# Bias matmuls laid ahead of the wait for their operand, four instead of one, in a fused eight-core image block

## Chip, cores and metric

The kernel runs on the 8 cores of one Trainium2 chip; every core computes 4 of 32 images and nothing is exchanged between cores. The metric is the device time of the slowest core in microseconds.

## What is computed

The reference is a chain of six layers over x of shape (32, 32, 32, 64): 1024 tokens of 64 features per image. The change lies in the first two of them:

```python
# L0: shifted window attention, then a feed-forward
x = x + out                                             # x1 below
h2 = _ln(x, ln2_g, ln2_b)
h2 = jax.nn.gelu(h2 @ fc1_w + fc1_b) @ fc2_w + fc2_b    # 64 -> 256 -> 64
x = x + h2                                              # x2 below
# L1: gate with a sum over the rows
left = pair @ W_left + b_left + (pair @ W_eq + b_eq)
right = pair @ W_right + b_right
gate = jax.nn.sigmoid(pair @ W_gate + b_gate)
out = left * jnp.sum(right, axis=2, keepdims=True) * gate
x = _layer_norm(out @ W_out + b_out + pair, ln_scale, ln_bias)
```

Behind them stand an attention over the tokens of an image, a mixture of experts that pools tokens, a second attention with projections, and a routed layer of experts.

## The kernel before

An image (TOK = 1024 tokens) lies in SBUF as 8 tiles (NT) of 128 tokens by 64 features, so one operation on "an image" is 128 partitions by 512 elements, and one PSUM bank holds that. There are eight banks. Each engine walks a list of steps written out by hand (ORDER); a step is `stage: name image number`, and steps of several images and of two stages are interleaved in it. Semaphores keep the order between engines. A step that must wait holds up everything that stands behind it on its engine.

Weights are stored as a sum of two f16 halves (`wa`, `wb`) and biases as two f16 rows in `bias`, whose other rows are zero. A bias enters a product as a matmul of its own: `ones16` (ones in two rows) against the bias row repeated 8 times, 512 columns wide, with start=True, so that it overwrites the bank. The products of the image's 8 tiles are then added to it.

The steps around the change, for image n, on TensorE (PE), ScalarE (ACT), VectorE (DVE) and GpSimd (POOL):

- `wide n 4` to `wide n 7`: first feed-forward in four quarters, 512 columns each (L856, L857), in turn into banks fb+1, fb, fb+1, fb. ACT makes gelu of every quarter twice (L656: f32 and f16, semaphore `gelued`), DVE their difference (L559, `gl_cut`).
- `wide n 8`: PE waits until the fourth difference is there (`gl_cut`), lays the bias of fc2 in bank fb+1 (L862, 1 matmul) and adds 48 products of 64 columns (L868). For image 0 there is also a wait for the weights' halves (`pairs_cut`). "fc2 n" below is this place.
- `wide n 9`: DVE makes x2 (L565), ACT its f16 half (L116), POOL the rest (L124), and x2b (L691).
- `gate n 0`: PE turns x2 (L138), DVE copies it out (L149, `cut1_xT`).
- `gate n 1`: PE waits for that copy, lays the bias of the right product in bank gb+1 (L370) and adds 16 products (L374, L375). ACT makes its f16 half rh (L665), DVE rl (L573). "right n" below is this place. L370 is also the bias of the left and gate products, in steps 2 and 3.
- `gate n 3` and `gate n 4`: the gate product waits for rl; then the row sums (L894, L896).

The waits of the two places in the code before:

```python
            if step == 8:
                pe.wait_ge(gl_cut, piece_count(n, 4, 3))
```

```python
            if step == 1:
                pe.wait_ge(cx["xT"], n + 1)
                ins = natural_bank(nc, net, bank(gb + 1), xT, "right")
```

Of the kernel before, what the change touches and what calls it, by code (L numbers as in the profile page):

```python
# [13 lines left out]
P = 128  # L14
# [4 lines left out]
NT = TOK // P  # L19
# [34 lines left out]
BIASES = {name: slice(C * j, C * j + C) for j, name in enumerate(("left", "gatel", "right", "fc2"))}  # L54
# [11 lines left out]
def over(ap, n):  # L66

    return ap.unsqueeze(1).to_broadcast([ap.shape[0], n, ap.shape[1]])
# [65 lines left out]
def turn(nc, ln, n1, w, bank, ident16):  # L134

    nc.tensor.wait_ge(ln["pair"], n1)
    for g in range(NT):
        last = nc.tensor.transpose(bank[:, g * P:(g + 1) * P], w["hl"][:, g, 0:2 * C], ident16)  # L138
    last.then_inc(ln["turned"], 1)
# [222 lines left out]
    return nc.tensor.matmul(out, xT[:, g * P:(g + 1) * P], net.wb[:, c], start=False, stop=True)  # L362


def natural_bank(nc, net, out, xT, name):

    c = COLS[name]
    n = c.stop - c.start
    if name in BIASES:
        nc.tensor.matmul(out[:, 0:NT * n], net.ones16[:, 0:P], over(net.bias[:, BIASES[name]], NT), start=True,  # L370
                         stop=False, skip_group_check=True)
    for g in range(NT):
        tile, x = out[:, n * g:n * g + n], xT[:, g * P:(g + 1) * P]
        nc.tensor.matmul(tile, x, net.wa[:, c], start=name not in BIASES, stop=False, skip_group_check=True)  # L374
        last = nc.tensor.matmul(tile, x, net.wb[:, c], start=False, stop=True, skip_group_check=True)  # L375
    return last
# [8 lines left out]
def stage_blocks(net):  # L385

    nc, sem = net.nc, net.sem
# [18 lines left out]
    bank, bank16 = net.bank, net.bank16  # L406
    wb, fb, gb = WINDOW_BANKS, WIDE_BANKS, GATE_BANKS
# [3 lines left out]
    qk_ready, high_taken, low_taken, laid, mask_laid = (sem("bl_" + s) for s in (  # L411
        "qk_projected", "high_taken", "low_taken", "laid", "mask_laid"))
# [5 lines left out]
    projected, hid_ready, gelued, gl_cut, ffn_out = (sem("bl_" + s) for s in (  # L418
        "projected", "hid_ready", "gelued", "gl_cut", "ffn_out"))
# [16 lines left out]
    def first(n):  # L436

        return n == 0
# [11 lines left out]
    def quarter(q):  # L450

        return q // 2, slice(512 * (q % 2), 512 * (q % 2) + 512)
# [284 lines left out]
    def tensor(pe):  # L737
# [94 lines left out]
        def merge(n, step):  # L832
            if step == 0:
                turn_from_windows(nc, co, n + 1, wa, bank16(wb + 3), net.perm16[:, 1])
            if step == 1:
                pe.wait_ge(co["xT"], n + 1)
                ins = natural_bank(nc, net, bank(wb + 2), wa["xT"], "proj")
                ins.then_inc(projected, 1)

        def wide(n, step):  # L840
            if step == 3:

                pe.wait_ge(ln1["xT"], min(n + LAG + 1, B))
                turn(nc, ln2, n + 1, ww, bank16(fb), net.ident16)
            if 4 <= step < 8:
                a, tok = quarter(step - 4)
                if step == 4:
                    pe.wait_ge(ln2["xT"], n + 1)
                    if not first(n):
                        pe.wait_ge(cx["normed"], n)  # L850
                if step >= 6:
                    pe.wait_ge(gelued, piece_count(n, 4, step - 6))
                c = slice(COLS["fc1"].start + P * a, COLS["fc1"].start + P * a + P)

                out = bank(fb + (step + 1) % 2)
                nc.tensor.matmul(out, net.wa[:, c], ww["xT"][:, tok], start=True, stop=False)  # L856
                nc.tensor.matmul(out, net.wb[:, c], ww["xT"][:, tok], start=False, stop=True).then_inc(hid_ready, 1)  # L857
            if step == 8:
                pe.wait_ge(gl_cut, piece_count(n, 4, 3))
                if first(n):  # L860
                    pe.wait_ge(net.pairs_cut, 2)
                nc.tensor.matmul(bank(fb + 1), net.ones16[:, 0:P], over(net.bias[:, BIASES["fc2"]], NT),  # L862
                                 start=True, stop=False, skip_group_check=True)
                for g in range(NT):
                    out, tok = bank(fb + 1)[:, C * g:C * g + C], slice(P * g, P * g + P)
                    for a in range(2):
                        for part, weight in ((glh, net.fc2h), (glh, net.fc2l), (gll, net.fc2h)):
                            ins = nc.tensor.matmul(out, part[:, a, tok], weight[:, a], start=False, stop=False,  # L868
                                                   skip_group_check=True)
                ins.then_inc(ffn_out, 1)  # L870

        def gate(n, step):
            xT = wg["xT"]
            if step == 0:
                if first(n):
                    pe.wait_ge(net.weights_cut, len(FED))
                else:
                    pe.wait_ge(stored["y"], n)
                turn(nc, cx, n + 1, wg, bank16(gb), net.ident16)
            if step == 1:  # L880
                pe.wait_ge(cx["xT"], n + 1)
                ins = natural_bank(nc, net, bank(gb + 1), xT, "right")
                ins.then_inc(r_ready, 1)
            if step == 2:
                ins = natural_bank(nc, net, bank(gb), xT, "left")
                ins.then_inc(left_ready, 1)
            if step == 3:
                pe.wait_ge(rl_taken, n + 1)
                ins = natural_bank(nc, net, bank(gb + 1), xT, "gatel")
                ins.then_inc(gate_ready, 1)  # L890
            if step == 4:

                pe.wait_ge(tanhed, n + 1)
                nc.tensor.matmul(bank(gb + 1), net.same16, rh[:].rearrange("p g c -> p (g c)"),  # L894
                                 start=True, stop=False)
                ins = nc.tensor.matmul(bank(gb + 1), net.same16, rl[:].rearrange("p g c -> p (g c)"),  # L896
                                       start=False, stop=True)
                ins.then_inc(rowsummed, 1)
            if step == 7:
                turn(nc, cu, n + 1, wg, bank16(gb + 1), net.ident16)  # L900
            if step == 8:
                pe.wait_ge(cu["xT"], n + 1)
                ins = natural_bank(nc, net, bank(gb), xT, "out")
                ins.then_inc(outed, 1)

        return {"norm": norm, "score": score, "shift": shift, "turn": turn_p, "weigh": weigh, "merge": merge,
                "wide": wide, "gate": gate}

    return {"sync": sync, "vector": vector, "scalar": scalar, "gpsimd": gpsimd, "tensor": tensor}


def piece_count(n, per, k):

    return per * n + k + 1
# [1732 lines left out]
```

## Time and profile before

| | us |
|---|---|
| median of 3 runs | 426.76 |
| lowest and highest of them | 426.06, 427.79 |
| the profiled execution | 429.87 |
| span of its slowest core, core 1 | 427.7 |
| span of its fastest core, core 5 | 417.1 |
| TensorE busy on core 1 | 311.1 (73%) |

The profiled execution is a run of its own, 3.1 us above the median. Its time is 2.2 us more than the span of its slowest core. The steps of the change run from about 80 to 172 us after the span's start. A granted clock of 1.00 in the rows is 2.4 GHz, and 0.50 is 1.2 GHz. PE's rows are pipelined: the distance between two starts is what a matmul takes of the engine, while its duration holds the way through the array too.

### The profile page before, as it was taken

The page shows a single profiled execution, that of the slowest core. Times are in us where ns is not written, and L with a number is a line of the kernel's source. Part 1 is how long each engine was busy: PE and PEld are TensorE (multiplying, and loading weights), DVE is VectorE, ACT ScalarE, POOL GpSimd, SP SyncE. Part 2 cuts the span into 40 slices and gives each one's busy share as a digit, 9 for nine tenths or more (in the row PEclk, how much of TensorE's full clock was granted, in tenths as well). Part 3 has the DMA queues.
Part 4 walks back from the last instruction along what each step waited for, and adds up shares of the span by engine and source line. Part 5 has one row for each costly group of instructions (what it writes and reads, how often), then busy time and mean ns, then how long its engine had stood idle before and what let it go on. Part 6 is the DMA issues. An engine that isn't in the chain of part 4 may idle for free.

```text
span 427.7 us, 10485 instructions; the slowest of 8 cores (417.1 to 427.7 us)
## 1 busy us (share of the span) xinstructions
PE 311.1 (73%) x4328; PEld 215.8 (50%) x4328; DVE 335.4 (78%) x601; ACT 285.4 (67%) x479; POOL 245.0 (57%) x189
## 2 busy tenths in 40 slices
PE   0447698697684758799858864769978998977661
PEld 0323455364562625377545563338867766974210
DVE  3579756868638569879977998797799998778893
ACT  1354658958547279759774942645959778885994
POOL 8445223162745953659970023314578688986796
PEclk9999969889858799899998995689999999999997
DMA  8824323210010011101010010000100000000011
GB/s 169 174 53 103 94 62 97 54 51 2 8 46 1 2 26 25 43 10 26 2 27 2 1 28 14 12 12 3 28 14 14 2 8 10 4 2 2 0 51 49
DMA packets 8649, 14.16 MB, mean 33 GB/s; under 512 B 2516, under 2 KB 3865, under 8 KB 8602
## 3 DMA queue, kind: packets, MB, share of 16 engines
q1 hardware_dynamic: 6008, 8.09, 7.6%
q10 hardware_dynamic: 2594, 5.41, 5.0%
q8 instruction: 34, 0.56, 0.6%
q14 instruction: 13, 0.11, 0.1%
HBM read 7.33 MB, written 1.05 MB: 20 GB/s over the span
## 4 chain that ended last, share of the span: by engine, by line
PE 32%; DVE 28%; ACT 16%; POOL 9%; issue 6%; DMA 3%; SPq 2%; ACTq 1%; POOLq 0%; DVEq 0%
ACT f_mixed_s L2002 5%; DVE a_nmax L1623 5%; DVE a_exl L1030 4%; POOL work_rstd L103 3%; POOL work_hl L124 2%; DVE work_xc L84 2%; PE banks L1760 2%; DMA su_fc<-in_fc_dram 2%; DVE work_xT L149 2%; DVE work_sum L78 2%; PE banks L138 2%; PE banks L826 2%; PE banks L1787 2%; PE banks L1789 2%; ACT bl_gel L656 2%
## 5 line engine op out<-in xcount | busy, mean ns | idle before, releaser
L103 POOL TENSOR_TENSOR work_rstd<-work_ss,nhalf 128x8 f32<-128x8 f32 x28 | 51.0, 1823 | 71.9 <-DVE work_ss L97 71.9
L1695 POOL TENSOR_TENSOR a_prl<-a_pr,a_prh 128x896 f16<-128x896 f32 x32 | 61.2, 1930 | 33.0 <-ACT a_prh L1675 32.9
L1623 DVE TENSOR_REDUCE a_nmax<-banks 128x1 f16<-128x1024 f32 x32 | 39.1, 1223 | 4.5 <-PE banks L1760 3.8
L1670 ACT ACTIVATE a_pr<-banks 128x1024 f32<-128x1024 f32 x32 | 32.2, 1019 | 13.7 <-PE banks L1789 12.7
L1030 DVE TENSOR_TENSOR a_exl<-a_ex,a_exh 128x1024 f16<-128x1024 f32 x28 | 36.8, 1338 | 3.1 <-ACT a_exh L1070 3.1
L124 POOL TENSOR_TENSOR work_hl<-work_xn,work_hl 128x504 f16<-128x504 f32 (+1 forms) x18 | 20.9, 1159 | 23.6 <-ACT work_hl L116 23.6
L1787 PE MATMUL banks<-a_qx,a_kh 128*128 128x128 f16 x256 | 31.9, 222 | 2.1 <-DVE a_qm L1627 2.1
L1789 PE MATMUL banks<-a_qm,a_kl 128*128 128x128 f16 x256 | 31.9, 222 | 0.0
L1063 ACT ACTIVATE a_ex<-banks,shift 128x1024 f32<-128x1024 f32 x28 | 30.3, 1107 | 1.2 <-PE banks L1120 0.9
L1675 ACT ACTIVATE a_prh<-a_pr 128x896 f16<-128x896 f32 x32 | 29.6, 948 | 0.5
L91 ACT ACTIVATE work_sq<-work_xc 128x512 f32<-128x512 f32 x28 | 17.6, 627 | 17.8 <-DVE work_xc L84 17.7
L1119 PE MATMUL banks<-work_xT 128*128 128x512 f16 x64 | 26.1, 409 | 4.1 <-ACT a_ex L1063 4.1
L138 PE MATMUL banks<-half_consts,work_hl 128*128 128x128 f16 x224 | 20.4, 247 | 11.3 <-POOL work_hl L124 8.3
L1787 PEld LDWEIGHTS banks<-a_qx,a_kh 128*128 128x128 f16 x256 | 25.3, 100 | 5.7 <-DVE a_qm L1627 4.4
L2002 ACT ACTIVATE f_mixed_s<-banks,f_gates 128x64 f32<-128x64 f32 x128 | 27.0, 500 | 0.9 <-PE banks L362 0.9
L1789 PEld LDWEIGHTS banks<-a_qm,a_kl 128*128 128x128 f16 x256 | 25.5, 100 | 1.1
L1120 PE MATMUL banks<-work_xT,a_xTb 128*128 128x512 f16 x64 | 26.0, 406 | 0.0
L138 PEld LDWEIGHTS banks<-half_consts,work_hl 128*128 128x128 f16 x224 | 16.2, 111 | 17.9 <-issue 11.8
L1152 PE MATMUL banks<-work_hl,a_exh 128*128 128x65 f16 x224 | 22.6, 196 | 3.2 <-DVE a_exl L1030 3.2
L110 POOL TENSOR_TENSOR work_xn<-work_xc,work_rstd 128x512 f32<-128x512 f32 x22 | 23.7, 1077 | 1.6
L1807 PE MATMUL banks<-a_vl,a_prh 128*128 128x65 f16 x224 | 24.0, 192 | 0.0
L1806 PE MATMUL banks<-a_vh,a_prh 128*128 128x65 f16 x224 | 24.0, 195 | 0.0
(270 smaller groups left out, 1167.8 us busy)
## 6 DMA issues: line engine op xcount, KB each, us to landing
staged<-in_experts_dram ACTq DMA_DIRECT2D x8, 256.0 KB, 3.9
staged<-in_experts_dram ACTq DMA_DIRECT2D x4, 512.0 KB, 3.6
bl_km<-qk_high SPq DMA_DIRECT2D x32, 32.0 KB, 2.0
a_xTb<-work_xT SPq DMA_DIRECT2D x8, 128.0 KB, 2.3
out_dram<-tokens SPq DMA_DIRECT2D x4, 256.0 KB, 2.1
bl_qg<-qk_high SPq DMA_DIRECT2D x12, 64.0 KB, 2.0
tokens<-in_x_dram SPq DMA_DIRECT2D x2, 256.0 KB, 6.8
tokens<-in_x_dram ACTq DMA_DIRECT2D x2, 256.0 KB, 10.3
```

Source lines behind the costliest of these rows:

```text
L103: nc.gpsimd.tensor_tensor(w["rstd"], w["ss"], nhalf, ALU.pow).then_inc(ln["rstd"], 1)
L124: engine.tensor_tensor(w["hl"][:, :, low:low + n], x[:, :, 0:n], w["hl"][:, :, high:high + n], ALU.subtract).then_inc(ln["pair"], 1)
L138: last = nc.tensor.transpose(bank[:, g * P:(g + 1) * P], w["hl"][:, g, 0:2 * C], ident16)
L1030: nc.vector.tensor_tensor(exl[:, k], exps(at), exh[:, k], ALU.subtract).then_inc(low, 1)
L1063: nc.scalar.activation(exps(at), ps_s[:, m % 2], ACT.Exp, bias=shift[:]).then_inc(exped, 1)
L1623: nc.vector.tensor_reduce(nmax[:, g, C:C + 1], ps_a, AX.X, ALU.max, negate=True).then_inc(maxed, 1)
L1670: nc.scalar.activation(pr[:, g % RING], ps_s[:, g % 2], ACT.Exp).then_inc(exped, 1)
L1675: nc.scalar.activation(prh[:, g % RING], pr[:, g % RING, 0:P * SPLIT], ACT.Copy).then_inc(high, 1)
L1695: nc.gpsimd.tensor_tensor(prl[:, r], pr[:, r, 0:P * SPLIT], prh[:, r], ALU.subtract).then_inc(low, 1)
L1787: nc.tensor.matmul(out, kh[h][:, keys], qx[h][:, queries], start=True, stop=False, skip_group_check=True)
L1789: last = nc.tensor.matmul(out, kl[h][:, keys], qm[h][:, queries], start=False, stop=True, skip_group_check=True)
L2002: ins = nc.scalar.activation(mixed_s[:, h, e, g // 2], ps_e[:, g % BANKS, C * e:C * e + C], ACT.Identity, scale=gates[q][h][:, g, e:e + 1])
```

## The change

In both places the bias goes to its bank ahead of the wait, and it is laid four times with start=True (the last one stands; three more matmuls of 512 columns per place). The fc2 bias now waits for the third quarter's gelu, which is the last reader of bank fb+1, and the products wait for the fourth difference as before. The right bias has no wait of its own. With 4 images there are 8 places, and 24 more matmuls per core.

```diff
+def lay_bias(nc, net, out, name):
+
+    nc.tensor.matmul(out, net.ones16[:, 0:P], over(net.bias[:, BIASES[name]], NT), start=True, stop=False,
+                     skip_group_check=True)
+
+
-def natural_bank(nc, net, out, xT, name):
+def natural_bank(nc, net, out, xT, name, laid=False):
 
     c = COLS[name]
     n = c.stop - c.start
-    if name in BIASES:
-        nc.tensor.matmul(out[:, 0:NT * n], net.ones16[:, 0:P], over(net.bias[:, BIASES[name]], NT), start=True,
-                         stop=False, skip_group_check=True)
+    if name in BIASES and not laid:
+        lay_bias(nc, net, out, name)
...
             if step == 8:
-                pe.wait_ge(gl_cut, piece_count(n, 4, 3))
                 if first(n):
                     pe.wait_ge(net.pairs_cut, 2)
-                nc.tensor.matmul(bank(fb + 1), net.ones16[:, 0:P], over(net.bias[:, BIASES["fc2"]], NT),
-                                 start=True, stop=False, skip_group_check=True)
+                pe.wait_ge(gelued, piece_count(n, 4, 2))
+                for _ in range(4):
+                    lay_bias(nc, net, bank(fb + 1), "fc2")
+                pe.wait_ge(gl_cut, piece_count(n, 4, 3))
...
             if step == 1:
+                for _ in range(4):
+                    lay_bias(nc, net, bank(gb + 1), "right")
                 pe.wait_ge(cx["xT"], n + 1)
-                ins = natural_bank(nc, net, bank(gb + 1), xT, "right")
+                ins = natural_bank(nc, net, bank(gb + 1), xT, "right", laid=True)
```

On PE at fc2 0 the program before reads as follows (L795 is the shift of a score bank, the bias is the row from `bias`, and what a row waits for stands in brackets).

```order
L375 MATMUL banks<-wb,work_xT 128x64
L795 MATMUL banks<-bl_top,half_consts 128x512 [waits bl_maxed]
L862 MATMUL banks<-bias,ones_55 128x512 [waits pairs_cut,bl_gl_cut]
L868 MATMUL banks<-fc2h,bl_glh 128x64
L868 MATMUL banks<-fc2l,bl_glh 128x64
```

The changed program at the same place; its lines lie five or six further down, and the bias is L367.

```order
L380 MATMUL banks<-wb,work_xT 128x64
L800 MATMUL banks<-bl_top,half_consts 128x512 [waits bl_maxed]
L367 MATMUL banks<-bias,ones_55 128x512 [waits bl_gelued,pairs_cut]
L367 MATMUL banks<-bias,ones_55 128x512 x3
L874 MATMUL banks<-fc2h,bl_glh 128x64 [waits bl_gl_cut]
```

The wait for `bl_gl_cut` has moved from the bias to the first product. On PE at right 1 before (L807 turns attention weights of image 3, L138 turns x2 of image 1):

```order
L807 MATMUL banks<-idents,bl_att 128x128 x3
L138 MATMUL banks<-half_consts,work_hl 128x128 [waits cut1_pair,y_ready]
L138 MATMUL banks<-half_consts,work_hl 128x128 x7
L370 MATMUL banks<-bias,ones_55 128x512 [waits cut1_xT]
L374 MATMUL banks<-wa,work_xT 128x64
```

And in the changed program:

```order
L812 MATMUL banks<-idents,bl_att 128x128 x3
L138 MATMUL banks<-half_consts,work_hl 128x128 [waits cut1_pair,y_ready]
L138 MATMUL banks<-half_consts,work_hl 128x128 x7
L367 MATMUL banks<-bias,ones_55 128x512 x4
L379 MATMUL banks<-wa,work_xT 128x64 [waits cut1_xT]
```

Four biases now stand between the turn and the wait for its copy. Nothing else changes its place on any engine.

## Rows read from the trace of the kernel before

**Rows 1.** The page: span, TensorE's granted clock in tenths over 40 slices.

```profile
span 427.7 us, 10485 instructions; the slowest of 8 cores (417.1 to 427.7 us)
...
PEclk9999969889858799899998995689999999999997
```

**Rows 2.** Spans and mean granted clock of two cores.

```profile
core 1: 427.7 us, clock 0.905
...
core 3: 425.0 us, clock 0.921
```

**Rows 3.** Waits of PE, 60 to 185 us, core 1: total, times, longest.

```profile
PE banks L862 <- DVE bl_gll L559: 6.5, 3, 4.7
...
PE banks L370 <- DVE work_xT L149: 1.6, 2, 0.8
```

**Rows 4.** Timeline of PE at fc2, core 1: start, duration; idle before, releaser.

```profile
81.68 0.39 PE L795 MATMUL banks<-bl_top,half_consts 128*128 128x512 f16 x1 [0.22 <-DVE bl_top L524]
82.28 0.39 PE L862 MATMUL banks<-bias,ones 128*128 128x512 f16 x1 [0.21 <-DVE bl_gll L559]
82.50 0.19 PE L868 MATMUL banks<-fc2h,bl_glh 128*128 128x64 f16 x1
...
108.13 0.39 PE L862 MATMUL banks<-bias,ones 128*128 128x512 f16 x1 [1.56 <-DVE bl_gll L559]
...
138.48 0.61 PE L862 MATMUL banks<-bias,ones 128*128 128x512 f16 x1 [4.70 <-DVE bl_gll L559]
138.88 0.26 PE L868 MATMUL banks<-fc2h,bl_glh 128*128 128x64 f16 x1
...
163.05 0.38 PE L862 MATMUL banks<-bias,ones 128*128 128x512 f16 x1
```

**Rows 5.** Timeline of PE at right 0 to right 3, core 1.

```profile
89.39 0.61 PE L370 MATMUL banks<-bias,ones 128*128 128x512 f16 x1
...
114.09 0.39 PE L370 MATMUL banks<-bias,ones 128*128 128x512 f16 x1 [0.79 <-DVE work_xT L149]
...
146.57 0.61 PE L370 MATMUL banks<-bias,ones 128*128 128x512 f16 x1
...
170.05 0.39 PE L370 MATMUL banks<-bias,ones 128*128 128x512 f16 x1 [0.79 <-DVE work_xT L149]
```

**Rows 6.** Chain of work in order of time, core 1: start, us, what.

```profile
148.07 0.61 ACT bl_rh L665
...
152.95 1.65 POOL work_rstd L103
```

**Rows 7.** Timeline of ACT, core 1, third quarter's gelu and x2.

```profile
133.97 0.68 ACT L656 ACTIVATE bl_glh<-banks,hid_bias 128x512 f16<-128x512 f32 x1
...
142.41 0.63 ACT L116 ACTIVATE work_hl<-bl_x 128x512 f16<-128x512 f32 x1 [5.56 <-DVE bl_x L565]
```

**Rows 8.** Timeline of POOL, core 1, at 142 us.

```profile
142.49 1.26 POOL L733 TENSOR_TENSOR tokens<-bl_scaled_y,rows 128x512 f32<-128x512 f32 x1
```

**Rows 9.** Timeline of DVE, core 1, at x2 of image 3.

```profile
165.38 0.68 DVE L565 SCALAR_TENSOR_TENSOR bl_x<-banks,bl_x 128x512 f32<-128x512 f32 x1
```

**Rows 10.** Busy time by stretch, core 1; the number behind POOL is the clock.

```profile
108.13:138.48 30.35, 21.05 (x255) 15.58 (x255) 18.53 (x35) 18.32 (x28) 18.83 (x15) 0.72 0.07 19
111.20:114.60 3.40, 1.75 (x23) 1.28 (x24) 2.52 (x4) 2.40 (x4) 3.21 (x3) 1.00 0.00 0
114.60:131.60 17.00, 15.54 (x152) 11.50 (x148) 6.75 (x16) 10.65 (x17) 10.50 (x9) 0.50 0.11 33
86.20:96.60 10.40, 10.40 (x143) 6.93 (x142) 6.16 (x10) 5.55 (x11) 6.01 (x5) 0.84 0.15 52
```

**Rows 11.** The stretch from fc2 1 to fc2 2, core 0.

```profile
105.28:131.37 26.09, 14.82 (x255) 10.77 (x255) 17.65 (x35) 18.20 (x28) 18.73 (x15) 0.98 0.07 22
```

**Rows 12.** The same, core 4.

```profile
103.48:131.93 28.45, 18.46 (x255) 13.68 (x255) 17.64 (x35) 18.31 (x28) 18.71 (x15) 0.82 0.07 20
```

**Rows 13.** The same, core 6.

```profile
109.70:135.79 26.09, 16.10 (x254) 11.99 (x255) 17.64 (x35) 18.37 (x28) 18.72 (x15) 0.93 0.08 22
```

## Prediction

> **What bounds the kernel now.** The page comes first: a span of 427.7 us, and a granted clock that drops to five or six tenths in slices around 60, 115 and 265 us and is near full elsewhere [rows 1]. The time before is that of the slowest core, and cores differ: core 1 ends at 427.7 us with a mean clock of 0.905, core 3 at 425.0 us with 0.921 [rows 2]. All cores do the same work, so a good part of the spread must come from the clock, and the forecast has to be one for the slowest of eight.
>
> Then the waits of PE in the stretch of the change. PE waits 6.5 us for the fourth gelu difference ahead of L862, 4.7 of it once, and 1.6 us for the turned x2 ahead of L370 [rows 3]. Those waits are the only room for the added matmuls. The timeline says where: there is a wait of 0.21 us at fc2 0, 1.56 at fc2 1, 4.70 at fc2 2 and none at fc2 3 [rows 4]; at the right products none for images 0 and 2 and 0.79 us for images 1 and 3 [rows 5].
>
> Last, the clock by stretch. From the bias of fc2 1 to that of fc2 2 the same 255 matmuls take core 0 26.09 us at a mean clock of 0.98 [rows 11]; core 6 also takes 26.09 at 0.93 [rows 13]; core 4 takes 28.45 at 0.82 [rows 12] and core 1 30.35 at 0.72 [rows 10]. So one short fall in this stretch costs nothing, a longer one 2.4 us, and the long one of core 1 4.3 us. On core 1 PE was busy for 1.75 us of the 3.4 ahead of the fall, by durations that count the way through the array; then it ran 17 us at 1.2 GHz [rows 10]. The thin stretch ahead of the fall is the one that holds the wait of right 1.
>
> **The change part by part.** A bias costs the distance to the next start: 82.28 to 82.50 is 0.22 us at 2.4 GHz, and 138.48 to 138.88 is 0.40 at 1.2 GHz [rows 4]. Three more cost 0.65 or 1.2 us, four cost 0.87 or 1.6 to 1.7. Where the wait is long enough all four are covered, and the one that used to follow the wait leaves the path: minus 0.22. No DMA and no work of another engine is added, and each place keeps its readers.
>
> - fc2 0: the instruction ahead starts at 81.68 and leaves PE at about 81.90. Four biases end at 82.77, where the products used to start at 82.50: +0.3.
> - right 0: no wait, and PE is busy for all of the 10.40 us from 86.2 to 96.6 [rows 10], so the three pass to what follows. The clock is low there at first, but a low stretch lasts a time and not a number of matmuls, so the work that is pushed past its end runs fast: +0.7, with bounds of 0.65 and 1.2.
> - fc2 1: 1.56 us of wait cover 0.87: −0.2.
> - right 1: 0.79 us of wait, and a little more by starts than by durations, cover about 0.87: −0.2. If the clock is already low, it is +0.4.
> - fc2 2: the bias may go when the third gelu ends (133.97 + 0.68 = 134.65 [rows 7]) and is long done at 138.48. The products start 0.4 earlier, but ACT's half of x2, which ends at 143.04 [rows 7], is used by POOL only after L733 at 143.75 [rows 8]: 0.7 us of slack, so 0.
> - right 2: no wait, clock low. ACT's rh follows at 148.07, and through DVE and POOL's power at 152.95 it is on the chain [rows 6]. The three cost 1.2 there if all of it stays at 1.2 GHz, 0.65 at 2.4: +1.0.
> - fc2 3: no wait, +0.65 on PE. x2 stands at 165.38 directly behind other DVE work, without a wait [rows 9]; 48 products of 0.03 us from 163.27 on end about 0.5 us before it. So +0.1.
> - right 3: −0.2 at best, behind a busy ACT; I take 0.
>
> The sum is 0.3 + 0.7 − 0.2 − 0.2 + 0 + 1.0 + 0.1 + 0 = +1.7 us at an unchanged clock. Its bounds: all at 2.4 GHz and fc2 3 hidden gives 0.3 + 0.65 − 0.2 − 0.2 + 0.65 − 0.2 = +1.0; fc2 0, right 0 and right 2 all at 1.2 GHz and fc2 3 in full gives 1.2 + 1.2 − 0.2 − 0.2 + 1.2 + 0.65 = +3.9, and 3.3 if fc2 0 pays 0.65.
>
> **The clock.** At right 1 the wait turns from 0.79 us of nothing into 0.87 us of columns, in a stretch where PE was barely half busy before the fall. At fc2 1, 1.56 us of wait are more than half filled too. If this keeps the clock at 2.4 GHz up to fc2 2, a core like core 1 gains 4.3 us, one like core 4 gains 2.4, ones like 0 and 6 nothing. In the profiled execution that would be 427.7 + 1.7 − 4.3 = 425.1 for core 1, and core 3 would become the slowest, at 425.0 [rows 2] + 1.7 = 426.7: a gain of only 1.0 on the maximum. The median of the timed runs is 3.1 below the profiled execution, so its slowest core is not always one with the long fall. I take half of core 1's saving, −2.1, as what the maximum sees. At fc2 2 the biases fill 0.87 of 4.70 us; I count nothing for it, since what runs faster there ends in POOL's slack anyway.
>
> The Trainium skill (TensorE: Matmul & The Clock Gate, "Why this matters for your kernels") ties a fall of the clock to one long idle gap between bursts of matmuls. By that rule the waits at fc2 1 and right 1 are too short to matter, only fc2 2 qualifies, and four biases leave most of its gap; the clock would be as before and the time 426.8 + 1.7 = 428.5. The trace stands against it here: no wait on core 1 near 114.6 is that long, and the clock fell. It remains a rival, below.
>
> **The rivals.** Likeliest: costs and the avoided fall nearly cancel, 426.76 + 1.7 − 2.1 = 426.4 us, within 425 to 428.
>
> More gain: the slowest core in most runs is one with the long fall, and it loses it entirely: 426.8 + 1.7 − 4.3 = 424.2. For it: the long fall is the largest single item in the profile. Against: core 3 is only 2.7 us behind core 1 and has no such fall to lose.
>
> No effect on the clock: the fall is decided by other gaps. 428.5. For it: 1.75 us of work were not enough before, and the biases add only 0.65 net. This is also what the page's rule gives.
>
> Nothing on the path: the three biases at right 0 and right 2 vanish in slack elsewhere and the clock stays as it is, 426.8. Against: PE without a gap for 10.4 us.
>
> Slower: PE meets the biases of right 0, right 2 and fc2 0 at 1.2 GHz and pays 3.3 us, with no fall avoided: 430.1. It decides once the cost at these three places exceeds 2.1 us with the clock else unchanged. For it: at right 0 and right 2 the clock was low on core 1. Against: a low stretch ends by time, and the rest is repaid at 2.4 GHz.
>
> **How the numbers follow.** 0.5% is 2.1 us, about what a measurement of this kernel can tell from no change. Chances: near cancel 0.43, more gain 0.24, no effect on the clock 0.17, nothing on the path 0.05, slower 0.11. The gain case is faster (0.24) with 0.04 from the edge of the first; of the 428.5 case a quarter lies past 428.9, and with the slower case that gives 0.15. That leaves 0.57 for within 0.5%. The range, from a little under the gain case to short of the slower one, is 423.4 to 429.3; the likeliest case's own is 425 to 428.
>
> **What would show it.** On every core the stretch from fc2 1 to fc2 2 should be near 26 us, none at 28 or 30, with a clock above 0.9. The products of fc2 0 start 0.3 later behind the last bias; right 0 follows at +0.7 or more; at fc2 1 and right 1 the first product, not the bias, has the wait in front, shortened to about 0.7 and near 0. At fc2 2 PE still shows a gap of about 3 us and the products still run at 1.2 GHz on most cores. The prediction is wrong if falls around right 1 still last ten us or more, if fc2 0 to fc2 1 grows by over 2 us on most cores, or if the clock holds through fc2 2 and the time drops below 424.

## The result, and the profile after

Over 20 timed runs each the changed kernel takes 427.72 us (median, 425.32 to 437.46) and the one before 425.34 (422.43 to 430.56). The ratio is 1.0047, with a 95% interval of 1.0026 to 1.0067: 0.5% slower, 2.0 us with an interval of 1.1 to 2.8. The medians differ by 2.4 us, but times are compared by ratios, which leave out executions in a slower state of the chip, such as that of 437.46 us (the profiled executions of the kernel before, 429.87 us, and of e6_fill2, 429.35, were slow ones too). Against my 426.4 us, counted from a median of three runs of 426.76, the time is inside the stated range, but the direction is wrong: I forecast 0.4 us faster.

The page of the changed kernel, slowest core, has 9 tenths of clock in the slice around 120 us, where [rows 1] has 5; lower ones stand around 80 us (6, where [rows 1] has 8) and around 143 us (6).

```profile
span 424.5 us, 10533 instructions; the slowest of 8 cores (418.5 to 424.5 us)
...
PEclk9999969699998689899999965589999999999997
```

Its spans of two cores (as [rows 2]): core 1 is a fast one here, so which core is slow is not a property of the core.

```profile
core 1: 419.2 us, clock 0.920
...
core 7: 424.5 us, clock 0.917
```

From the first product of fc2 1 to the first of fc2 2, busy time by engine and the clock behind POOL, core 7 and core 1. This answers to [rows 10] to [rows 13], which run from bias to bias and showed 26.1 to 30.4 us. All eight cores now take 25.85 to 25.88.

```profile
108.59:134.46 25.87, 16.21 (x261) 11.19 (x261) 17.66 (x35) 18.22 (x28) 18.71 (x15) 1.00 0.08 23
```

```profile
105.88:131.74 25.86, 16.22 (x261) 11.21 (x261) 17.67 (x35) 18.19 (x28) 18.70 (x15) 0.98 0.08 23
```

So the forecast on the clock came true in this stretch, and yet the kernel is slower. The timeline of PE on core 1 shows the places as [rows 4] and [rows 5] did; columns are start, duration, and in brackets the idle time before.

```profile
80.06 0.39 PE L800 MATMUL banks<-bl_top,half_consts 128*128 128x512 f16 x1
80.28 1.03 PE L367 MATMUL banks<-bias,ones 128*128 128x512 f16 x4
81.15 0.19 PE L874 MATMUL banks<-fc2h,bl_glh 128*128 128x64 f16 x1
...
104.17 1.03 PE L367 MATMUL banks<-bias,ones 128*128 128x512 f16 x4
105.88 0.20 PE L874 MATMUL banks<-fc2h,bl_glh 128*128 128x64 f16 x1 [0.69 <-DVE bl_gll L564]
...
110.68 1.03 PE L367 MATMUL banks<-bias,ones 128*128 128x512 f16 x4
111.62 0.20 PE L379 MATMUL banks<-wa,work_xT 128*128 128x64 f16 x1
...
128.22 1.04 PE L367 MATMUL banks<-bias,ones 128*128 128x512 f16 x4 [0.73 <-ACT bl_glh L661]
131.74 0.23 PE L874 MATMUL banks<-fc2h,bl_glh 128*128 128x64 f16 x1 [2.48 <-DVE bl_gll L564]
...
138.72 1.87 PE L138 MATMUL banks<-half_consts,work_hl 128*128 128x128 f16 x16 [3.39 <-POOL work_hl L124]
140.38 1.91 PE L367 MATMUL banks<-bias,ones 128*128 128x512 f16 x4
```

At fc2 0 the four take 0.87 us without a wait. At fc2 1 and right 1 they fit into it (the wait left is 0.69 us and none). At fc2 2 the gap behind them is still 2.48 us, and at 1.2 GHz the products start about 50 ns apart instead of about 30. At right 2 the first product follows at 142.09, 1.71 us after the first bias; before, on core 1, it followed 0.40 us after the only one:

```profile
145.01 1.63 PE L138 MATMUL banks<-half_consts,work_hl 128*128 128x128 f16 x16 [2.73 <-POOL work_hl L124]
146.57 0.61 PE L370 MATMUL banks<-bias,ones 128*128 128x512 f16 x1
146.97 0.26 PE L374 MATMUL banks<-wa,work_xT 128*128 128x64 f16 x1
```

One thing here I had not looked for: PE's turn of x2 of image 2 comes 6.98 us after the first fc2 2 product (131.74 to 138.72). Before, those products start at 138.88 [rows 4] and the turn at 145.01 (row above), 6.13 us later. POOL's half of x2 (L124), which the turn waits for, is longer now. DVE's L84, which it meets, takes the mean off x2 for the next norm. The changed kernel, core 1, POOL:

```profile
135.74 1.26 POOL L738 TENSOR_TENSOR tokens<-bl_scaled_y,rows 128x512 f32<-128x512 f32 x1
136.97 1.61 POOL L124 TENSOR_TENSOR work_hl<-bl_x,work_hl 128x512 f16<-128x512 f32 x1
```

DVE beside it:

```profile
136.87 0.69 DVE L84 SCALAR_TENSOR_TENSOR work_xc<-work_sum,bl_x 128x512 f32<-128x512 f32 x1
```

The kernel before, core 1, POOL and then DVE at the same place:

```profile
143.71 1.15 POOL L124 TENSOR_TENSOR work_hl<-bl_x,work_hl 128x512 f16<-128x512 f32 x1
```

```profile
143.95 1.46 DVE L84 SCALAR_TENSOR_TENSOR work_xc<-work_sum,bl_x 128x512 f32<-128x512 f32 x1
```

Here whoever starts first takes its own time, 0.69 or 1.15 us, and the other is stretched, to 1.61 or 1.46. Before, POOL was first; now DVE is, since the products are done 0.4 us sooner in relation to POOL's row of work. The order alone decides: in all sixteen profiles but that with 14 biases (below), DVE starts first on 55 cores, and there POOL ends 1.01 to 1.02 us after DVE's end; POOL starts first on 65, and there DVE ends 0.55 us after POOL's. So the two overlap by 0.14 us only (1.15 − 1.01, 0.69 − 0.55). POOL is the one on the path. The same pair in the kernel before, on core 3, whose bias and first nine products still ran at 2.4 GHz and so came earlier:

```profile
140.48 1.63 POOL L124 TENSOR_TENSOR work_hl<-bl_x,work_hl 128x512 f16<-128x512 f32 x1
```

```profile
140.41 0.69 DVE L84 SCALAR_TENSOR_TENSOR work_xc<-work_sum,bl_x 128x512 f32<-128x512 f32 x1
```

Before, POOL's operation took 1.15 us on 5 of 8 cores and 1.6 on 3; after, 1.60 to 1.62 on all 8. The Trainium skill (SBUF — State Buffer, "SBUF: two separate sides") states that VectorE and GpSimd share a pair of ports by an exclusive lock, held for a whole instruction by whichever starts first, and that a VectorE operation with two SBUF inputs takes part in it against a GpSimd operation that reads SBUF. L84 has two inputs in SBUF and L124 reads from it, and the rows agree: 0.69 and 1.61, or 1.15 and 1.46.

### The profile page after: what moved, and what is told of

Read it like the earlier page. It is cut to its first block, busy times and chain, and to the rows that moved or that the text cites. A ratio compares the mean times of both kernels' runs of the same rounds, so it can differ in the third digit from the quotient of the medians.

```text
span 424.5 us, 10533 instructions; the slowest of 8 cores (418.5 to 424.5 us)
## 1 busy us (share of the span) xinstructions
PE 311.7 (73%) x4352; PEld 214.3 (50%) x4352; DVE 335.8 (79%) x601; ACT 285.3 (67%) x479; POOL 243.9 (57%) x189
## 4 chain that ended last, share of the span: by engine, by line
PE 32%; DVE 28%; ACT 17%; POOL 12%; issue 6%; DMA 2%; ACTq 1%; POOLq 0%; DVEq 0%
ACT f_mixed_s L2010 6%; DVE a_nmax L1631 5%; DVE a_exl L1038 4%; POOL work_rstd L103 4%; POOL work_hl L124 3%; PE banks L1768 2%; DMA su_fc<-in_fc_dram 2%; PE banks L138 2%; DVE work_xc L84 2%; DVE work_sum L78 2%; DVE work_xT L149 2%; DVE work_ss L97 2%; PE banks L1795 2%; ACT bl_gel L661 2%; PE banks L1797 2%
## 5 line engine op out<-in xcount | busy, mean ns | idle before, releaser
L1038 DVE TENSOR_TENSOR a_exl<-a_ex,a_exh 128x1024 f16<-128x1024 f32 x28 | 37.8, 1376 | 2.2 <-ACT a_exh L1078 2.1
L124 POOL TENSOR_TENSOR work_hl<-work_xn,work_hl 128x504 f16<-128x504 f32 (+1 forms) x18 | 20.9, 1160 | 23.8 <-ACT work_hl L116 23.8
L138 PE MATMUL banks<-half_consts,work_hl 128*128 128x128 f16 x224 | 20.1, 245 | 14.3 <-POOL work_hl L124 11.3
L138 PEld LDWEIGHTS banks<-half_consts,work_hl 128*128 128x128 f16 x224 | 16.1, 111 | 21.2 <-issue 14.2
L1128 PE MATMUL banks<-work_xT,a_xTb 128*128 128x512 f16 x64 | 25.0, 391 | 0.0
L116 ACT ACTIVATE work_hl<-work_xn 128x504 f16<-128x504 f32 (+1 forms) x20 | 12.7, 636 | 17.5 <-POOL work_xn L110 13.1
L149 DVE COPY work_xT<-banks 128x1024 f16<-128x1024 f16 x24 | 16.5, 688 | 9.5 <-PE banks L138 8.5
```

The source lines that it names most:

```text
L124: engine.tensor_tensor(w["hl"][:, :, low:low + n], x[:, :, 0:n], w["hl"][:, :, high:high + n], ALU.subtract).then_inc(ln["pair"], 1)
L1038: nc.vector.tensor_tensor(exl[:, k], exps(at), exh[:, k], ALU.subtract).then_inc(low, 1)
```

## The experiments

All kernels but the repeats of before and after, and the one behind the wait, are built from the changed one with a number of biases per image, 0 meaning the place as before (one, behind the wait):

```diff
+FC2_LAID = (4, 4, 4, 4)
+RIGHT_LAID = (4, 4, 4, 4)
...
-                pe.wait_ge(gelued, piece_count(n, 4, 2))
-                for _ in range(4):
+                if FC2_LAID[n]:
+                    pe.wait_ge(gelued, piece_count(n, 4, 2))
+                for _ in range(FC2_LAID[n]):
                     lay_bias(nc, net, bank(fb + 1), "fc2")
                 pe.wait_ge(gl_cut, piece_count(n, 4, 3))
+                if not FC2_LAID[n]:
+                    lay_bias(nc, net, bank(fb + 1), "fc2")
...
-                for _ in range(4):
+                for _ in range(RIGHT_LAID[n]):
                     lay_bias(nc, net, bank(gb + 1), "right")
                 pe.wait_ge(cx["xT"], n + 1)
-                ins = natural_bank(nc, net, bank(gb + 1), xT, "right", laid=True)
+                ins = natural_bank(nc, net, bank(gb + 1), xT, "right", laid=RIGHT_LAID[n] > 0)
```

The table has, as means over the eight cores of each profile in us: A, from the first product of fc2 0 to that of fc2 1; B, from there to fc2 2, and how many cores took 28 us or more; D, from there to the first gelu of image 3; and PL, POOL's L124 for x2 of image 2. Ratios are against the kernel before in the same session, with 95% intervals.

| kernel | fc2 | right | A | B (cores over 28) | D | PL | ratio |
|---|---|---|---|---|---|---|---|
| before | 0000 | 0000 | 25.30 | 27.32 (3) | 17.69 | 1.33 | |
| before_again | 0000 | 0000 | 25.33 | 27.05 (3) | 17.83 | 1.39 | |
| after | 4444 | 4444 | 25.42 | 25.87 (0) | 19.42 | 1.61 | 1.0047 (1.0026 to 1.0067) |
| after_again | 4444 | 4444 | 25.28 | 25.87 (0) | 19.44 | 1.61 | 1.0046 (1.0015 to 1.0077) |
| e1_once | 1111 | 1111 | 24.42 | 26.72 (3) | 18.45 | 1.60 | 0.9994 (0.9964 to 1.0025) |
| e2_behind | 4444 | 4444 | 25.77 | 28.46 (8) | 16.81 | 1.15 | 1.0081 (1.0052 to 1.0109) |
| e3_waits | 0440 | 0404 | 24.81 | 26.07 (0) | 18.56 | 1.60 | 1.0005 (0.9975 to 1.0036) |
| e4_nowaits | 4004 | 4040 | 26.14 | 27.45 (4) | 17.92 | 1.15 | 1.0055 (1.0026 to 1.0084) |
| e5_wait1 | 0400 | 0400 | 24.56 | 26.40 (0) | 17.54 | 1.21 | 0.9969 (0.9943 to 0.9995) |
| e13_wait1_again | 0400 | 0400 | 24.09 | 26.25 (0) | 17.59 | 1.15 | 0.9965 (0.9936 to 0.9994) |
| e14_wait1_r02 | 0400 | 4440 | 25.29 | 26.37 (0) | 18.17 | 1.15 | 1.0016 (0.9990 to 1.0041) |
| e6_fill2 | 0 4 14 0 | 0404 | 24.60 | 25.86 (0) | 18.50 | 1.15 | 0.9977 (0.9946 to 1.0007) |
| e7_fc2_2_once | 0010 | 0000 | 24.52 | 27.01 (4) | 18.61 | 1.61 | |
| e8_right2 | 0000 | 0040 | 25.14 | 27.32 (3) | 18.61 | 1.38 | |
| e11_right1_only | 0000 | 0400 | 25.18 | 26.21 (0) | 17.75 | 1.26 | |
| e12_fc2_1_only | 0400 | 0000 | 25.14 | 27.52 (4) | 17.62 | 1.21 | |

The runs without a ratio were executed once, for their profile. A mean of A mixes cores with and without a low stretch. At 2.4 GHz throughout, A is 24.32 before, 24.10 with the bias of fc2 1 moved, 24.74 after and 24.97 with the costly places alone.

Two theories run through the first four texts. Theory 1: the matmuls added where PE has no wait make the loss, and the clock kept at right 1 is a real gain. Theory 2: that gain never counts for the slowest core, and what costs is the earlier start of the products of fc2 2.

**The places with a wait alone.** FC2_LAID = (0, 4, 4, 0), RIGHT_LAID = (0, 4, 0, 4).

> Four biases ahead of the wait at fc2 1, fc2 2, right 1 and right 3 alone, where PE waits; the other four places as before. Theory 1 (the loss is made by the extra matmuls where PE has no wait, the gain in the clock at right 1 is real): from the first product of fc2 0 to that of fc2 1 24.1 to 24.3 us on cores at 2.4 GHz, from there to fc2 2 25.9 us on all cores with no fall of ten us, from there to fc2 3 about 24.8 (0.4 of it since the products of fc2 2 start earlier); time 0.3 to 0.8% under before and about 1% under the changed kernel. Theory 2 (the clock saved there never counts for the slowest core, and what costs is the earlier start of the fc2 2 products): the last stretch is 26 us or more as in the changed kernel, and the time is the same as before or slower.

A and B came as theory 1 had them, D did not: with the earlier start of fc2 2 it should have grown by about 0.3 and grew by 0.8. The time is that of before, where theory 1 wanted 0.3 to 0.8% less. So theory 1 is right on A and B and wrong on the time, and theory 2's second half holds something.

**The places without a wait alone.** FC2_LAID = (4, 0, 0, 4), RIGHT_LAID = (4, 0, 4, 0).

> Four biases at fc2 0, fc2 3, right 0 and right 2 alone, where PE has no wait or almost none. Theory 1: stretch fc2 0 to fc2 1 about 25.0 us at 2.4 GHz (0.65 over before), fc2 1 to fc2 2 as before with long falls of the clock on some cores (26.1 to 30.5), fc2 2 to fc2 3 about 25.8 to 26.4; time 0.4 to 0.9% over before, above the changed kernel. Theory 2: the last stretch is as before but for 0.65 us, and the time is within 0.3% of before.

A is 24.97 on the two cores at 2.4 GHz, 0.65 over before; B shows four cores at 28.7; the ratio is 1.0055, no faster than the changed kernel. Theory 1 holds here on time and stretches but one: D grew by only 0.2, so right 2 costs less in this company than I took.

**Ahead, but once.** All eight numbers 1.

> All eight biases ahead of the wait, but once each: no added matmul. Theory 1: 0.2 us less in the stretches with waits, long falls of the clock around right 1 still there on some cores, time the same as before within 0.3%. Theory 2: the last stretch is longer by about 1 us than before since the fc2 2 products start earlier, and the time is slower by 0.2 to 0.4%.

Moving the bias is nearly free and moves nothing: 0.9994. Three cores still have 28 us in B. The gain of 0.2 in A and the loss behind it (D +0.7, of which B at 2.4 GHz gives back 0.4) nearly cancel.

**Four times, but behind the wait.** The only edit to the changed kernel:

```diff
                 if first(n):
                     pe.wait_ge(net.pairs_cut, 2)
-                pe.wait_ge(gelued, piece_count(n, 4, 2))
-                for _ in range(4):
-                    lay_bias(nc, net, bank(fb + 1), "fc2")
                 pe.wait_ge(gl_cut, piece_count(n, 4, 3))
+                for _ in range(4):
+                    lay_bias(nc, net, bank(fb + 1), "fc2")
...
-                for _ in range(4):
-                    lay_bias(nc, net, bank(gb + 1), "right")
                 pe.wait_ge(cx["xT"], n + 1)
+                for _ in range(4):
+                    lay_bias(nc, net, bank(gb + 1), "right")
```

> Four biases in all eight places, but behind the wait as before. Theory 1: every place pays 0.65 us at 2.4 GHz, also where the change hid them: stretch fc2 0 to fc2 1 about 25.6, fc2 1 to fc2 2 about 26.7 at 2.4 GHz, fc2 2 to fc2 3 about 26; time 0.7 to 1.1% over before. Theory 2: no part of the cost depends on hiding; fc2 1 to fc2 2 as in the changed kernel, 25.9, and a time like the changed kernel's.

The slowest of all, 1.0081. A is 25.62 at 2.4 GHz as expected; B is 28.3 to 28.5 on every core and not 26.7. I had left out that fc2 2 is at 1.2 GHz when its wait ends, so its three biases are 1.2 us, and there was a low stretch besides: on all eight cores one of 3.4 us starts within 0.4 us of right 1's first bias. So the same four matmuls at the same place do not keep the clock up when they stand behind the wait; none of these falls lasts ten us, though. D is the shortest of all and PL 1.15 on all cores: the products come late enough for POOL to be first every time.

**fc2 1 and right 1 alone.** FC2_LAID and RIGHT_LAID = (0, 4, 0, 0).

> Four biases ahead of the wait at fc2 1 and right 1 alone. All of the clock's gain and none of the places that cost, so if the saved falls count for the slowest core this is the fastest of all: fc2 0 to fc2 1 24.1 us at 2.4 GHz, fc2 1 to fc2 2 near 26.1 with no fall of ten us, fc2 2 to fc2 3 24.4 as before; time 0.3 to 0.8% under before. If the saving was over-counted from one execution: the same stretches, and a time within 0.3% of before.

The first version that is faster than before: 0.9969. No core over 27 us in B, and D as before. The slowest in B are cores 3 and 7 with 26.7; core 3, with the clock at 0.89:

```profile
103.52:130.21 26.69, 16.95 (x257) 12.10 (x258) 18.05 (x35) 18.09 (x28) 19.11 (x15) 0.89 0.08 22
```

**One bias ahead at fc2 2.** FC2_LAID = (0, 0, 1, 0), RIGHT_LAID all 0.

> One bias, ahead of the wait, at fc2 2 alone; nothing else moved. If the earlier products of fc2 2 cost something of their own (DVE's L84 then starts ahead of POOL's half of x2 and slows it), fc2 2 to fc2 3 grows by the 0.2 to 0.4 us of the earlier start and another 0.4 to 0.5, to 25.0 to 25.3. If not, it grows by the earlier start alone, to 24.6 to 24.8.

From first product to first product fc2 2 to fc2 3 took 25.36 us on the mean, where the two profiles of before have 24.49 and 24.62: the first reading. PL is 1.60 to 1.64 on all eight cores. POOL and DVE on core 0:

```profile
135.72 1.62 POOL L126 TENSOR_TENSOR work_hl<-bl_x,work_hl 128x512 f16<-128x512 f32 x1
```

```profile
135.63 0.69 DVE L86 SCALAR_TENSOR_TENSOR work_xc<-work_sum,bl_x 128x512 f32<-128x512 f32 x1
```

One matmul that leaves the path at fc2 2 lets DVE go first, here by 0.09 us, and POOL pays 0.45. (Lines are two further down than in the changed kernel.)

**Four at right 2.** FC2_LAID all 0, RIGHT_LAID = (0, 0, 4, 0).

> Four biases at right 2 alone. The term was put at 1.0 us with bounds 0.65 and 1.2: fc2 2 to fc2 3 at 25.1 to 25.6 where before has 24.4. If DVE or POOL hide it, it stays below 24.8.

fc2 2 to fc2 3 is 25.32 on the mean, within what was expected, and D grew by 0.85.

**The kernel before, once more.**

> The kernel before, unchanged, for eight more cores. If long falls of the clock around right 1 are as common as in the first profile (3 of 8 cores, mean of fc2 1 to fc2 2 27.3 us), at least two cores here show 28 us or more. If the first profile was an unlucky draw, none or one does.

Three of eight cores again, at 28.27, 28.68 and 28.68 us. The first profile was no unlucky draw in their number, but its 30.52 on core 1 is rare: no other core of the two has more than 28.7, and in all profiles such a length comes only once more, on one core of the run with four at right 2 (30.50).

**The changed kernel, once more.**

> The changed kernel, unchanged, for eight more cores and more rounds. Stretches as in its first profile: fc2 1 to fc2 2 25.9 us on all cores, POOL's half of x2 of image 2 at 1.60 us on all cores, fc2 2 to the gelu of image 3 at 19.4. If the terms read from the stretches (2.0 us of cost, about 1 us of the clock saved) are all there is, the time is 0.1 to 0.4% over before; if the saving never counts, 0.4 to 0.6%.

All stretches as in the first profile, and 1.0046: at the upper end, not at the one that the terms give.

**Fill the long wait.** FC2_LAID = (0, 4, 14, 0), RIGHT_LAID = (0, 4, 0, 4).

> As the run with biases in the four waits, but 14 of them at fc2 2, which fill about 3 of the 4.3 us of wait. The clock should then stand at 2.4 GHz when the products of fc2 2 start on all cores, and they take 1.6 us where they took 2.8 to 3.4 with the low clock. If POOL sets the pace there, the time is that of the run with four (within 0.3%) and PE's next turn still comes 7.0 us after the products' start; if the clock sets it, 1 us less.

The clock stands at 2.4 GHz at fc2 2 on all eight cores, and the products are all issued within 1.38 us, where the mean before is 2.39. PE on core 0:

```profile
124.91 3.19 PE L369 MATMUL banks<-bias,ones 128*128 128x512 f16 x14 [0.73 <-ACT bl_glh L663]
128.43 0.20 PE L879 MATMUL banks<-fc2h,bl_glh 128*128 128x64 f16 x1 [0.33 <-DVE bl_gll L566]
```

And PE's next turn comes 6.95 us after the first product, as with the low clock. POOL on core 0, and DVE's operation:

```profile
132.44 1.69 POOL L740 TENSOR_TENSOR tokens<-bl_scaled_y,rows 128x512 f32<-128x512 f32 x1
134.09 1.15 POOL L126 TENSOR_TENSOR work_hl<-bl_x,work_hl 128x512 f16<-128x512 f32 x1
```

```profile
132.31 0.69 DVE L86 SCALAR_TENSOR_TENSOR work_xc<-work_sum,bl_x 128x512 f32<-128x512 f32 x1
```

DVE is so early that it now meets POOL's operation before, which takes 1.69 instead of 1.26. A full microsecond of PE's time is worth nothing there. The ratio, 0.9977, is 0.3% under that of e3 (1.0005), within what was expected and within both intervals.

**Which wait decides.** RIGHT_LAID = (0, 4, 0, 0) with fc2 as before, then FC2_LAID = (0, 4, 0, 0) with right as before.

> Four biases ahead of the wait at right 1 alone. If it is this wait whose filling keeps the clock, fc2 1 to fc2 2 stays under 27 us on all eight cores; if it is that at fc2 1, two or more cores show 28 us or more.

> Four biases ahead of the wait at fc2 1 alone. If the wait at right 1 is the one that decides, two or more of eight cores still show a fall of ten us and 28 us or more from fc2 1 to fc2 2; fc2 0 to fc2 1 is 24.1 at 2.4 GHz.

It is the wait at right 1: with it filled no core is over 26.3 us, with that at fc2 1 alone filled four of eight are over 28. Fills at right 1 only (cores 0 and 4), then at fc2 1 only (cores 0 and 4):

```profile
103.93:130.17 26.24, 15.56 (x258) 11.00 (x257) 17.84 (x35) 18.19 (x28) 19.11 (x15) 0.98 0.07 22
```

```profile
105.85:132.11 26.26, 15.57 (x258) 11.00 (x257) 17.83 (x35) 18.21 (x28) 19.13 (x15) 0.96 0.06 22
```

```profile
105.94:134.74 28.80, 18.81 (x254) 13.99 (x255) 18.05 (x35) 18.28 (x28) 19.09 (x15) 0.78 0.08 20
```

```profile
106.27:134.95 28.68, 18.70 (x254) 13.74 (x255) 18.05 (x35) 18.31 (x28) 19.11 (x15) 0.77 0.06 20
```

**Does the saving survive the cost?** e13 is e5 once more; e14 adds RIGHT_LAID = (4, 4, 4, 0) to it.

> The run with biases at fc2 1 and right 1 alone, once more. If the saved falls do count for the slowest core, the ratio is again below 1 by 0.2 to 0.4%; if the first result was chance, within 0.1% of 1.

> The same, and four biases at right 0 and right 2, where PE has no wait. By stretches these cost 0.65 and 0.85 us, so the time should be 1.5 us (0.35%) over the run beside it on the same chip. If cost and saving simply add up, it ends within 0.2% of before; if the saving is lost once these are there (falls in other places, another core slowest), it is 0.3 to 0.5% over before like the changed kernel.

The saving is real: 0.9965 in a second session. With right 0 and right 2 it is 1.0016, so these two cost 0.51% or 2.2 us in the time, with 1.1 to 1.2 us either way on each ratio; by the stretches they cost 1.25 (0.65 in A, 0.6 in D), against 1.5 expected. Within these intervals cost and saving add up, and e14 ends within 0.2% of before. The step from e14 to the changed kernel adds fc2 0 (0.3), the order of DVE and POOL at fc2 2 (0.45), and fc2 3 and right 3 with little: 0.75 us, which makes 1.0034, inside both intervals of the changed kernel.

## Why the prediction was wrong

The step that failed most is the clock: its term was put at −2.1 us and measured about −1.2. In the sum of the costs two terms were mis-sized as well, fc2 2 (put at 0, measured +0.45) and right 1 (put at −0.2, measured 0). With these sizes the costs outweigh the saving, and the kernel is slower.

**The costs.** Sum forecast +1.7. By the stretches: fc2 0 +0.3 as said. Right 0 with fc2 1: A at 2.4 GHz went from 24.32 to 24.74, +0.42 against +0.7 − 0.2. For the rest take B and D together, since an earlier start only moves time from one to the other: 26.25 (B at 2.4 GHz) + 17.76 (mean D) before, 25.87 + 19.43 after, +1.3, where I had 0.8 (right 1 −0.2, fc2 2 0, right 2 +1.0). fc2 3: from the first gelu of image 3 to its x2 it is 8.69 and 8.65 us in the profiles before, 8.73 and 8.82 after, so about the +0.1 forecast, though the other profiles lie anywhere from 8.45 to 9.02. In all +2.1 and not +1.7. Two terms hold the difference. At right 1 nothing was gained: B with only that place filled is 26.25 at 2.4 GHz, as before. The chain of the kernel before shows why. On core 5, which stays at 2.4 GHz there, it goes through POOL while PE is at right 1, so PE's part is not on the path:

```profile
105.70 1.16 POOL work_hl L124
106.86 1.67 POOL bl_x2b L691
108.53 1.01 POOL work_xn L110
```

On core 2, whose clock is low from 111.2 us on for ten us, PE is on it, and this is how a long fall costs time:

```profile
111.63 0.61 PE banks L370
...
114.00 1.86 PE banks L826 x32
```

At fc2 2 I set 0, because POOL's slack of 0.7 us hides an earlier ACT copy. The slack does hide that, but not what comes with it: DVE's L84 goes ahead of POOL's L124, and POOL, the engine on the path, takes 0.45 longer. e7 shows it with a single moved matmul. Right 2 cost 0.85 alone (e8) and 0.86 from e3 to after, but 0.2 from before to e4 and 0.6 from e5 to e14; 1.0 was somewhat high.

**The clock.** This step failed by size. That filling the wait at right 1 keeps the clock is shown. In the seven profiles with it unfilled or filled once, the clock falls within about 1 us of that place on 33 of 56 cores, and on 24 of them B is 28 us or more (6 of 16 in the two of the kernel before). Behind the wait (e2) it falls on 8 of 8. In the eight profiles with four biases ahead of the wait it falls there on 0 of 64; on 9 of these it falls 5 to 6 us later, for 3.4 us (on 2 of the 56 it does so 4.5 us later), and B is at most 26.71. But I priced this at −2.1 us, half of the longest fall in the one profile I had. Its worth in the time is what e5 and e13 show: 0.33%, 1.4 us, of which 0.2 is the bias of fc2 1 that leaves the path, so −1.2, by the two intervals together with about 0.8 either way. A fall of ten us costs 2.4 us, but only some cores have one, and the time is that of the slowest, which may be slow for another reason (core 3 and core 6 in the first profile lost 2.4 us in A instead, 26.7 against 24.3).

**The sum.** 1.7 − 2.1 was to be −0.4. With the terms as measured it is 2.1 − 1.2 = +0.9, and the time says +2.0 with a lower bound of 1.1. So the direction follows from the two sizes, and about a microsecond stays open.

One suspect is the maximum over the cores: every core pays a cost, only those with the fall have the saving, and the time is that of the slowest. The spans of all cores in the timed runs do not bear this out for the whole change. In the session of after_again the mean of the eight spans went from 420.3 to 422.3 us, by 2.0 with 0.6 either way, just as much as that of the slowest core (2.0, with 1.1). The mean core's saving in e5 and e13 was 1.2 and 0.5 us (0.6 and 0.4 either way), and right 0 and right 2 cost it 1.0 from e13 to e14 (0.5 either way), near the 1.25 of the stretches. On the mean core the terms thus make 2.1 − 0.9 + 0.2 = +1.4, where the +0.2 takes the bias of fc2 1 out of the saving, against 2.0 with 0.6 either way: what is open there is no more than the interval.

The profiles show less than the time: from the first product of fc2 0 to x2 of image 3 the mean core takes 79.0 and 78.9 us in the two before and 79.4 in both after, +0.5, to which the 0.3 ahead of fc2 0 comes. One execution each is a small sample: the mean spans of the two profiles before are 421.7 and 420.4 us, the first of them well above the 420.3 of the timed runs. The cost does not lie further on, for from x2 of image 3 to the end the mean core takes 261.0 and 261.1 us before, 260.8 and 261.0 after.

**The rivals.** "No effect on the clock", 428.5, was nearest in number (1.7 over before), but by luck: the clock was affected. The rule of the Trainium skill (TensorE: Matmul & The Clock Gate, "Why this matters for your kernels") that a long idle gap makes the clock fall does not decide here: the wait at right 1 is 0.79 us [rows 5], and filling it stopped the fall there on all 64 cores. "Slower" was priced at 3.3 us with all places at 1.2 GHz; A grew by no more on cores that were low for 3.4 us at right 0 (25.86 to 26.30, +0.44) than on cores at 2.4 GHz (+0.42). "More gain" was wrong: a fall as long as core 1's stood on 1 of 16 cores before, and the time gained 1.4 us (e5, e13) where the falls were removed without the costly places.

**What was said to show it.** B near 26 us on every core: right. Products of fc2 0 later by 0.3, waits of 0.7 and near 0 at fc2 1 and right 1: right (from the row ahead of the bias, 81.68 to 82.50 was 0.82 us [rows 4] and 80.06 to 81.15 is 1.09, so 0.27; 0.69 and none). A gap of about 3 us left at fc2 2 and most products at 1.2 GHz: 2.48 us, and 6 of 8 cores.

## What to carry to other kernels

Added matmuls for the sake of the clock belong only where a wait covers them, and ahead of that wait; the same four matmuls gained 0.33% at two places and lost 0.8% when six more places got them too. A fall of the clock is worth what it costs the slowest core, not what it costs the core on which it is longest: one profile is too few, and the stretches of all cores should be read before a price is set. And an operation that comes sooner is not free even where its consumer has slack: ask which pairs of DVE and POOL operations now meet in the other order.

## What was not expected of the hardware

- Two operations of DVE and POOL that read SBUF exclude each other at this place: DVE takes 0.69 us and POOL 1.61 if DVE starts 0.1 us ahead, POOL 1.15 and DVE 1.46 if POOL starts 0.24 us ahead. With DVE earlier still (e6, 1.8 us ahead), 0.43 us land on POOL's operation before.
- The clock fell without a long gap. On core 1 of the kernel before it fell after a stretch with PE busy for 1.75 of 3.4 us [rows 10], and then stayed low for 17 us although PE was busy for 15.5 of them. With four matmuls in the wait of 0.79 us it did not fall there on any of 64 cores; with the same four behind that wait it fell on all eight.
- A short low stretch at a place where PE has spare time costs nothing: 26.09 us at a mean clock of 0.93 [rows 13] as at 0.98 [rows 11]. The chain runs through POOL there.
